# A transformer block on eight cores: a new order of the instructions, and two steps of the feed-forward tail placed later

## What was changed

Every engine's list of calls up to the second feed-forward round has a new order; the loops `for t in range(1, 5)` are written out. `Norm`'s waits on `qT_done`, `kT_done` and `qlo_done` move into its own functions. In the rounds, the square and the mean-square root of an output tile come 1 step later and its residual addition 5 steps later. The work is otherwise the same.

```diff
+SQUARE_AFTER, ADD_AFTER = 1, 5
...
 SP:
             load_x(0)
+            load_positions()
+            load_key_weights()
+            load_query_weights(0)
+            load_query_weights(1)
             load_ctx(0)
...
             spread_shift(5, 1)
-            store_ratios()
+            load_piece(7)
+            load_last_scale()
             spread_q_high(7)
...
-            load_piece(8)
             spread_ratios(4)
-            load_last_scale()

             for m in range(chunks):
                 f.store(sp, m)
...
 VectorE:
             spread_nibbles(8)
             join_signs(8)
             last_scaled()
-            residual(6)
             divide(7, 0)
+            divide(7, 1)
             f.dve_scale(dve, 0, 0, 1, 2)
-            divide(7, 1)
+            attn_lo(7)
             f.gated(dve, 0, 0)
-            attn_lo(7)
             residual(7)
...
 TensorE:
+            keep_busy(16)
+            keep_busy(20)
+            keep_busy(9)
+            keep_busy(12)
             x_transpose(0)
-            keep_busy(16)
+            keep_busy(6)
+            keep_busy(13)
             k_project(0)
             q_project(0, 0)
             q_project(0, 1)
             k_transpose(0)
-            keep_busy(20)
-            keep_busy(9)
             q_transpose(0)
+            x_transpose(1)
             v_project(0)
-            x_transpose(1)
-            keep_busy(12)
-            keep_busy(6)
             q_project(1, 0)
             q_project(1, 1)
             scores(0, 0)
             k_project(1)
             q_transpose(1)
             scores(0, 1)
-            keep_busy(13)
             shift_turn(0, 0)
...
+    def tile_after(self, m, i, x, late):
+
+        back = 8 * (KI * m + i) + x - LAG - late
+        if back >= 0 and back % 2 == 0 and back // 8 % KI == KI - 1 and back // 8 < KI * self.chunks:
+            return back // 8 // KI, back % 8 // 2
+        return None
...
-            if down and down[1] == KI - 1:
-                self.residual(dve, down[0], down[2])
+            tile = self.tile_after(m, i, x, ADD_AFTER)
+            if tile:
+                self.residual(dve, *tile)
```

More of the change, by code:

```diff
@@ L257, in _ @@
             load_x(0)
+            load_positions()
+            load_key_weights()
+            load_query_weights(0)
+            load_query_weights(1)
             load_ctx(0)
[L259 to L262, removed]
+            load_query_weights(2)
+            load_query_weights(3)
@@ L272, in _ @@
+            load_value_weights()
+            load_piece(0)
             spread_k_high(0)
@@ L288, in _ @@
             spread_shift(0, 1)
[L289 to L292, removed]
             spread_q_high(2)
-            spread_shift(1, 0)
             spread_q_low(2)
             spread_k_high(2)
+            spread_shift(1, 0)
             spread_k_low(2)
[L299 to L309, removed]
+            load_piece(2)
@@ new lines, in _ @@
+            load_ctx(4)
+            spread_shift(1, 1)
+            load_bias()
+            load_x(6)
+            load_piece(1)
+            spread_q_high(3)
+            spread_q_low(3)
+            spread_shift(2, 0)
+            spread_k_high(3)
+            load_ctx(5)
+            load_x(7)
+            spread_k_low(3)
+            load_piece(3)
+            spread_shift(2, 1)
+            spread_shift(3, 0)
+            spread_q_high(4)
+            spread_q_low(4)
+            load_piece(4)
@@ new lines, in _ @@
+            spread_k_high(4)
+            spread_k_low(4)
+            load_ctx(6)
+            store_ratios()
+            load_ctx(7)
+            spread_shift(3, 1)
+            load_piece(5)
+            spread_q_high(5)
+            spread_shift(4, 0)
+            spread_q_low(5)
+            spread_k_high(5)
+            spread_k_low(5)
+            spread_shift(4, 1)
+            spread_k_high(6)
+            spread_shift(5, 0)
+            load_piece(6)
+            spread_q_high(6)
+            spread_q_low(6)
@@ L398, in _ @@
             rope_add_k(0)
+            rstd(1)
+            rope_add_q(0)
             value_weight_low(0)
             value_weight_low(1)
-            rope_add_q(0)
-            rstd(1)
+            ctx_lo(1)
+            set_values()
+            set_ones()
+            rstd(2)
+            rope_add_q(1)
+            rope_add_k(1)
+            rstd(3)
+            ctx_lo(2)
             out_weight_low(0)
+            rope_add_q(2)
+            rope_add_k(2)
             out_weight_low(1)
@@ L406, in _ @@
             out_weight_low(3)
[L407 to L410, removed]
+            ctx_lo(3)
+            rope_add_q(3)
+            rope_add_k(3)
+            rstd(4)
             add_bias(0)
             add_bias(1)
-            rstd(3)
-            ctx_lo(2)
-            rope_add_q(2)
             add_bias(2)
[L417 to L424, removed]
+            ctx_lo(4)
+            rope_add_q(4)
+            rope_add_k(4)
+            add_bias(3)
+            rstd(5)
+            ctx_lo(5)
+            rope_add_q(5)
+            add_bias(4)
+            rstd(6)
+            rope_add_k(5)
+            add_bias(5)
+            ctx_lo(6)
+            rstd(7)
+            rope_add_q(6)
+            rope_add_k(6)
+            add_bias(6)
             ctx_lo(7)
+            norm.rstd(pool, 0)
+            add_bias(7)
             rope_add_q(7)
-            norm.rstd(pool, 0)
             rope_add_k(7)
-            add_bias(7)
             f.h_low(pool, 0, 0)
@@ L589, in _ @@
             x_hi(2)
+            v_copy(1)
+            weight_high(O_PARTS[0])
             ctx_hi(2)
-            gu_copy(0)
-            v_copy(1)
+            weight_high(O_PARTS[1])
+            weight_high(O_PARTS[2])
+            weight_high(O_PARTS[3])
             row_high(0, 1)
             exps(0, 0)
-            gu_copy(1)
             exps(0, 1)
@@ L598, in _ @@
             exps(0, 2)
+            av_copy(0, 0)
+            exps(0, 3)
             row_high(1, 0)
             k_hi(2)
[L601 to L620, removed]
+            x_hi(3)
@@ new lines, in _ @@
+            av_copy(0, 1)
+            gu_copy(0)
+            gu_copy(1)
+            v_copy(2)
+            ctx_hi(3)
+            row_high(1, 1)
+            exps(1, 0)
+            exps(1, 1)
+            q_hi(3)
+            attn_hi(0)
+            k_hi(3)
+            av_copy(1, 0)
+            row_high(2, 0)
+            exps(1, 2)
+            exps(1, 3)
+            x_hi(4)
+            gu_copy(2)
+            gu_copy(3)
+            ctx_hi(4)
+            row_high(2, 1)
+            exps(2, 0)
@@ new lines, in _ @@
+            v_copy(3)
+            av_copy(1, 1)
+            exps(2, 1)
+            attn_hi(1)
+            gu_copy(4)
+            q_hi(4)
+            av_copy(2, 0)
+            row_high(3, 0)
+            k_hi(4)
+            gu_copy(5)
+            exps(2, 2)
+            exps(2, 3)
+            x_hi(5)
+            ctx_hi(5)
+            row_high(3, 1)
+            av_copy(2, 1)
+            v_copy(4)
+            attn_hi(2)
+            exps(3, 0)
+            exps(3, 1)
+            q_hi(5)
@@ new lines, in _ @@
+            gu_copy(6)
+            gu_copy(7)
+            av_copy(3, 0)
+            k_hi(5)
+            row_high(4, 0)
+            exps(3, 2)
+            exps(3, 3)
+            ctx_hi(6)
+            x_hi(6)
+            av_copy(3, 1)
+            v_copy(5)
+            gu_copy(8)
+            gu_copy(9)
+            exps(4, 0)
+            row_high(4, 1)
+            exps(4, 1)
+            attn_hi(3)
+            q_hi(6)
+            exps(4, 2)
+            av_copy(4, 0)
+            k_hi(6)
@@ L622, in _ @@
+            row_high(5, 0)
             x_hi(7)
+            exps(4, 3)
+            v_copy(6)
             ctx_hi(7)
+            exps(5, 0)
+            av_copy(4, 1)
+            gu_copy(10)
             row_high(5, 1)
[L625 to L628, removed]
+            exponential_table()
             exps(5, 1)
+            attn_hi(4)
             q_hi(7)
-            attn_hi(4)
-            exps(5, 2)
             k_hi(7)
             row_high(6, 0)
+            exps(5, 2)
@@ L637, in _ @@
             av_copy(5, 1)
+            exps(6, 0)
+            norm.high(act, 0, 0, 0)
             row_high(6, 1)
-            exps(6, 0)
+            v_copy(7)
             exps(6, 1)
-            norm.high(act, 0, 0, 0)
             attn_hi(5)
+            norm.high(act, 0, 0, 1)
+            down_copy(0)
+            av_copy(6, 0)
+            norm.high(act, 0, 0, 2)
+            row_high(7, 0)
             exps(6, 2)
[L644 to L647, removed]
+            down_copy(1)
             exps(6, 3)
-            norm.high(act, 0, 0, 2)
             av_copy(6, 1)
@@ L902, in _ @@
             rope_k(0)
-            rope_q(0)
-            k_lo(0)
             stats(1)
             mean_variance(1)
+            rope_q(0)
             normalise(1)
+            k_lo(0)
             q_lo(0)
@@ L936, in _ @@
```

(265 more changed lines are left out.)

194 lines of the change are left out of this document (87 added, 107 removed).

## The computation

```python
def layer(x, ctx, pos):                        # x (64, 128, 512), ctx (64, 128, 256), 64 tiles of 128 rows
    xn = layernorm(x)
    q = rope((xn @ Wq).reshape(b, n, 32, 16), pos)        # 32 heads of 16
    k, v = split(ctx @ Wkv)
    k = rope(k.reshape(b, n, 32, 16), pos)
    w = softmax(einsum('bqhd,bkhd->bhqk', q, k) / 4)
    x = x + einsum('bhqk,bkhd->bqhd', w, v).reshape(b, n, 512) @ Wout + bout
    xn = layernorm(x)
    gate, up = split(xn @ dequant_fp4(gate_up).T)         # 2 x 1408 columns, a scale for each 128 inputs
    y = (silu(gate) * up) @ dequant_fp4(down).T           # scales for each 128 of 1408 inputs
    return x + y / sqrt(mean(y * y) + 1e-6)
```

## Baseline

| | us |
|---|---|
| median of 3 runs | 331.71 (330.91 to 333.16) |
| the profiled execution | 334.08 |
| its span, slowest core (7) | 331.3 |
| spans of the eight cores | 325.0 to 331.3 |
| granted clock of the eight cores | 0.960 (core 7) to 0.987 |
| PE / DVE / ACT / POOL busy | 299.5 / 242.5 / 202.1 / 88.3 |

### Profiler output for the unedited kernel

The page is one execution under the profiler, slowest core; times in us unless marked ns, Lnnn a source line. Parts: engine busy times, 40 slices in busy tenths (PEclk is TensorE's granted clock), DMA queues, the critical chain, the costliest instruction groups (busy, mean ns, idle before and its releaser), DMA issues.

```text
span 331.3 us, 5887 instructions; the slowest of 8 cores (325.0 to 331.3 us)
## 1 busy us (share of the span) xinstructions
PE 299.5 (90%) x2164; PEld 236.8 (71%) x2164; DVE 242.5 (73%) x411; ACT 202.1 (61%) x334; POOL 88.3 (27%) x104
## 2 busy tenths in 40 slices
PE   0998989999999999999994779999999989999983
PEld 0887757788888888877863556887777858888852
DVE  4656976878888878998861234988998667777784
ACT  5523274446546565534675288786777778787764
POOL 5088471032322322150000022132121153131330
PEclk9999975799999999999999599999999999999998
DMA  5966834425263334335613000000000030000003
GB/s 201 251 196 149 194 81 130 129 84 170 73 178 98 116 113 122 110 94 153 200 43 103 2 0 0 2 1 0 2 0 0 2 128 1 0 3 0 0 0 127
DMA packets 16460, 26.96 MB, mean 81 GB/s; under 512 B 2928, under 2 KB 5040, under 8 KB 16432
## 3 DMA queue, kind: packets, MB, share of 16 engines
q1 hardware_dynamic: 16432, 26.59, 27.6%
HBM read 11.52 MB, written 2.12 MB: 41 GB/s over the span
## 4 chain that ended last, share of the span: by engine, by line
PE 74%; DVE 8%; ACT 5%; issue 4%; DMA 3%; SPq 3%; POOL 2%; POOLq 0%; ACTq 0%; DVEq 0%
PE scores L1677 7%; PE scores L1679 6%; PE misc_b L1040 6%; PE misc_a L1040 6%; PE av_ps L1151 6%; PE turned L1705 5%; PE turned L1134 5%; PE misc_c L1040 5%; PE scores L1112 5%; PE misc_b L1051 3%; PE misc_a L1677 3%; PE misc_a L1679 3%; PE misc_c L1051 2%; PE misc_b L1705 2%; SPq L166 2%
## 5 line engine op out<-in xcount | busy, mean ns | idle before, releaser
L1501 POOL TENSOR_TENSOR h<-gated,h 128x512 fp32r<-128x512 f32 x22 | 28.3, 1287 | 142.5 <-ACT h L1557 142.5
L1534 ACT ACTIVATE scores<-scores,gu_scale_columns 128x512 f32<-128x512 f32 x75 | 49.2, 663 | 19.1 <-PE scores L1679 19.1
L1677 PE MATMUL scores<-zT,w_gu 128*128 128x512 f32 x120 | 48.8, 406 | 4.2 <-DVE scores L1603 2.0
L1679 PE MATMUL scores<-zT,w_gu 128*128 128x512 f32 x120 | 47.2, 393 | 0.0
L809 DVE TENSOR_REDUCE shift<-scores 128x8 f32<-128x1024 f32 x32 | 39.0, 1219 | 8.8 <-PE scores L1112 8.7
L506 ACT ACTIVATE et<-turned 128x1024 f32<-128x1024 f32 x32 | 32.8, 1024 | 17.9 <-PE turned L1134 10.9
L1677 PEld LDWEIGHTS scores<-zT,w_gu 128*128 128x128 f32 x120 | 22.8, 190 | 13.1 <-ACT scores L1534 3.0
L1622 DVE TENSOR_TENSOR turned<-turned,ratio 128x512 f32<-128x512 f32 x40 | 27.6, 693 | 4.9 <-PE turned L1705 4.8
L1534 ACT ACTIVATE misc_a<-misc_a,gu_scale_columns 128x512 f32<-128x512 f32 x35 | 23.2, 662 | 10.3 <-PE misc_a L1679 10.3
L1040 PE MATMUL misc_a<-wkv,cT 128*128 128x512 f32 x96 | 28.9, 441 | 0.3 <-ACT v L497 0.3
L1040 PE MATMUL misc_b<-wo,aT 128*128 128x512 f32 x96 | 25.9, 406 | 0.7 <-DVE aT L773 0.7
(11 more groups left out here) (150 smaller groups left out, 602.8 us busy)
## 6 DMA issues: line engine op xcount, KB each, us to landing
kstack<-kT SPq DMA_DIRECT2D x48, 128.0 KB, 2.9
qstack<-qT SPq DMA_DIRECT2D x48, 128.0 KB, 2.9
ratio<-down_ratios SPq DMA_DIRECT2D x5, 512.0 KB, 5.3
x_all<-in_x SPq DMA_DIRECT2D x8, 256.0 KB, 4.6
out<-x_all SPq DMA_DIRECT2D x8, 256.0 KB, 2.0
packed<-in_L_ffn_gate_up_packed SPq DMA_DIRECT2D x5, 256.0 KB, 3.0
ctx<-in_ctx SPq DMA_DIRECT2D x8, 128.0 KB, 2.8
wkv_raw<-in_L_xattn_Wkv SPq DMA_DIRECT2D x2, 512.0 KB, 7.2
```

The lines of the kernel that those rows point to most:

```text
L1501: engine.tensor_tensor(b.h[1][i % RING][:, :], b.gated[i % RING][:, :], b.h[0][i % RING][:, :].bitcast(F32), ALU.subtract).then_inc(sem.hl ...
L1534: act.activation(self.bank(s), self.bank(s), ACT.Copy, scale=self.scale(s, g)).then_inc(self.sem.act_scaled, 1)
L1677: self.nc.tensor.matmul(self.bank(s), w.gu[:, g, column:column + P], zT[1][:, g, :], start=(g == 0), stop=False, skip_group_check=True)
L1679: self.nc.tensor.matmul(self.bank(s), w.gu[:, g, column:column + P], zT[0][:, g, :], start=False, stop=True, skip_group_check=True).then_i ...
```

## Measured

Run time went down by 3.0%.

| | before | after |
|---|---|---|
| median on the same chip, 4 runs each | 332.43 us | 322.06 us (321.87 to 323.57) |
| ratio | 1 | 0.970 (95% interval 0.965 to 0.975) |
| the profiled execution | 334.08 us | 321.87 us |
| its span, slowest core | 331.3 us (core 7) | 320.1 us (core 3) |
| span of core 7 | 331.3 us | 319.6 us |

The change makes the kernel 3.0% faster.

The account below looks back on a forecast made before the run. TensorE was taken to set the end, so order wins only where it stands still or runs at a low clock. From 331.7 us, minus 7 (hole), 2 (start) and 0.5 (chunk boundary) gave about 322 us, range 315 to 329.

Parts of the forecast that it names:

- The hole near 180 us: Where TensorE stands still, busy 2.02 of 8 us: transfer with issue and clock together counted as minus 7 us.
- the transfer of the last group's scale ends the hole: Last load of the sync engine's list lands at 182.6 us; VectorE's residual and TensorE's transposes were said to wait for it.
- 4.8 us for the transfer and its issue: Near 180 us: gain counted from issuing the last scale's load before tile 7's spreads, about 4.8 us.
- The term for the clock: In the 6 us after 182.6 us, granted clock 0.59 need not fall: 5.45 us of work would take 3.2, about 2 gained.
- the start gives 2 us: At the kernel's start, idle transposes move ahead of the first real one, where TensorE waits anyway: minus 2 us in all.
- the slow 3.41 us: Before the key projection, 16 idle transposes at half speed cost this on the chain; nineteen warm ones would take 2.3 us.
- at most 0.5 us at the chunk boundary: Later square and residual in the feed-forward rounds change at most 0.5 us there, counted as minus 0.5.
- The other side: TensorE cold in tile 0, low clock 12 us longer (6 us), 5 us of attention waits: 333 us; over 1% slower 0.05.

## Afterwards

### Why the prediction was right in its sum and wrong in its steps

The forecast was 322 us with a range of 315 to 329, and 322.06 us was measured. That the sum came out is luck: the misses balanced each other. The hole near 180 us, where TensorE stands still, gave almost twice the 7 us counted and the chunk boundary more than its 0.5; against that the start, counted as a gain of 2 us, was a loss, and attention got longer.

**The main cause.** The hole closed, mostly because ScalarE copies two blocks of down weights earlier, among the exponentials of tile 6 (a move in ScalarE's list, which the cut diff does not show). In the kernel before, the second of those copies ran at 176.6 us; only then was the buffer free into which the last piece of packed FP4 weights is loaded; VectorE stood 8.75 us at the unpacking of that piece, with the residual of tile 6 behind it in its list, and TensorE waited 6.0 us for that residual, because its next transposes write the PSUM tile that the residual reads. With the two copies moved alone, nothing else, the kernel before ran at a ratio of 0.976: 2.4 of the 3.0%. With ScalarE's copies put back late in the changed kernel, it ran at 0.984 instead of 0.970 and lost 1.4%. The second figure is smaller because other moves of the change cover part of the same wait: the residual placed ahead of the unpacking gave 1.2% when it was moved alone. The Trainium skill, "PSUM — Partial Sum Buffer", section "Engine vs sequencer instructions", says that the queues of ScalarE, VectorE and GpSimd are strictly first in, first out. This case's trace agrees: the residual's input was ready at 176.7 us, and it ran at 183.2 us, behind the unpacking.

**The step that failed: "the transfer of the last group's scale ends the hole".** The prediction read the chain of waits, in which that transfer of 4.02 us is the longest piece, and counted it as removed. The chain names only what came last. VectorE waited 8.75 us for the FP4 piece and then 0.75 us more for the scale; without the scale the piece would have held everything nearly as long. The same chain has ScalarE's copy, 0.97 us at 176.72, right ahead of the loads, just before the rows that the prediction read. With the load of the scale moved early alone, the ratio was 0.995, and TensorE's wait of 6.0 us was still 5.8. The term "4.8 us for the transfer and its issue" was worth 1.2 us by the scale alone. The prediction also took the transposes that stood waiting for those of the second norm; they are those of tile 7's attention output.

**The size of the hole: 7 us counted, 12.9 us measured** in the stretch from the first gate product to the second norm (58.3 to 45.4 us, mean of the cores). The early copies alone took 7.6 us from it and the early scale 1.2; both in one kernel, with the later square and addition, took 8.8. The order of the rest took another 4.0. The term for the clock was right in kind: in the six us right behind the hole TensorE's granted clock was 0.50 to 0.68 of full speed on the eight cores (0.59 on the slowest), and after the change it is 1.00 from 165 to 200 us on all of them. It has a second face: with the residual moved alone, TensorE idled 3.7 us a little later on the slowest core and the next ten us ran at 0.54 (2.4 to 4.2 us and 0.53 to 0.85 on the eight), so that the kernel gained only 1.2%. How much of the 12.9 us is clock and how much is waiting was not separated. The two levels of the clock show in one matmul of 512 columns: TensorE gave 0.43 us to it right after the hole and 0.23 us elsewhere. The Trainium skill, "TensorE: Matmul & The Clock Gate", section "Wait — 56ns, not 53.3ns?", has 427 and 216 ns for it at 1.2 and 2.4 GHz; the trace agrees to within 0.02 us.

**The step "the start gives 2 us" was wrong in sign.** The 57 idle transposes moved ahead of the first real one, and the slow 3.41 us went from the chain, as was said. But the prediction looked at TensorE's list alone. In the new order ScalarE waits for the key weights and loads its sine tables before it copies the first context tile. The chain of waits of core 7 after, at the start:

```profile
1.64 7.58 DMA wkv_raw<-in_L_xattn_Wkv
...
9.25 1.15 ACT wkv L524 x2
...
10.42 1.28 ACT L510
...
14.05 0.32 ACT cT L530
...
14.43 0.74 POOL cT L399
...
15.30 1.92 PE misc_a L1201 x6
```

The key projection starts at 15.3 us, where it started at 13.4 before, and TensorE waits 2.5 us for that context tile with nothing to do. Nor did the idle transposes keep the clock up: on core 7 it was 1.00 from 15 to 33 us before, and after the change it was 0.74 and 0.69 from 15 to 21 us and 0.50 from 27 to 30; the first twelve query matmuls took 4.3 us instead of 2.9. On the average core the first scores come 1.9 us later. With the old start of all engines put back, the changed kernel ran at 0.962 instead of 0.970; those intervals overlap a little, but its first scores came 1.7 us and its first gate product 3.1 us earlier.

**The step "at most 0.5 us at the chunk boundary" was right in kind and too small.** It was worth 1.9 us of span (103.2 to 101.3 us) and 1.5 us of time when made alone: the scaling that TensorE needs went ahead of three additions that wait for a root on GpSimd. TensorE's wait of 1.6 us for VectorE stood in the waits of the kernel before and was not counted.

**The other side**, low clock for 12 us more and 5 us of new waits in attention (333 us), came true in part. The granted clock from 15 to 60 us fell from 0.97 to 0.89 (mean of the cores). From 60 to 165 us TensorE stood still for 2.2 to 3.1 us on each core, where it had been 0 to 0.6, and the attention stage took 3.1 us longer. On core 7 itself the low clock from 48 to 60 us went from 0.50 to 1.00 and came back elsewhere, 0.86 from 12 to 48 us and 0.75 from 72 to 84. It did not decide, because the hole gave more.

By parts, the mean span fell by 9.7 us (327.9 to 318.2): the start cost 1.9 and attention 3.1, the hole gave 12.9 and the end 1.9. The median fell by 10.4 us. Three of the moves, the copies, the scale and the late square and addition, made together in the old order, ran at 0.970 of the kernel before, as fast as the whole change.

### What to carry to other kernels

A chain of waits shows the last of several things that an instruction, or the ones before it in its list, waited for. Before counting the longest piece of it as a gain, look at the waits of the engine that stood still, and ask what arrived just before: that sets what remains. When a load is late, look at what frees its buffer; here it was a copy on an engine with time to spare, placed a few calls too late. And when hundreds of calls move, cut both traces at marks that both have: here two stretches lost 5 us that the total hides.

### What the runs showed that was not expected

The early copies (7.6 us) and the early scale (1.2 us) added up to what both gave together (8.8 us at most, 58.3 to 49.5), though each ends a different wait of the same engine.

The load of the last piece (192 KB) took 4.2 to 7.1 us in the changed kernel, 7.1 on core 7, against 2.4 there before. In the changed kernel a broadcast of ratios (512 KB) is issued 0.4 us ahead of it and four more right behind it. The four behind are not enough to explain it: with the copies put back late the same four followed, the one ahead went out 6 us earlier, and the load took 2.3 to 3.0 us on seven cores and 4.7 on one. Whether the broadcast right ahead is the reason was not tested.

Moving a wait can keep much of its cost: with the residual moved alone, an idle of 3.7 us on the slowest core, where the kernel before had 6.0 on its slowest, was followed by ten us at 0.54 of the clock, where it had been six at 0.59.
